# Attention block on one core: maxima through TensorE, bias products on ScalarE, and a reordered first image

## The chip, the cores and the metric

The kernel runs on one core of a Trainium2 chip. Its time is the device time of the program in microseconds, the median of several executions. Engines are TensorE (PE), VectorE (DVE), ScalarE (ACT), GpSimd (POOL) and SyncE (SP, which only issues transfers here). "Granted clock" is the share of TensorE's full clock of 2.4 GHz that it was given: 1.00 or 0.50 (1.2 GHz).

## The reference, cut to what matters

```python
# x: (16, 512, 32, 32) f32; qkv_w: (1536, 512); proj_w: (512, 512)
hn  = group_norm(x, 32 groups) * gamma + beta
qkv = einsum('bchw,oc->bohw', hn, qkv_w) + qkv_b
q, k, v = split(qkv)                      # each b, n=1024, c=512
attn = softmax(q @ k.T / sqrt(512))
out  = einsum('bchw,oc->bohw', attn @ v, proj_w) + proj_b
return x + out
```

## The kernel before

**Folded weights.** q·k is computed as hnᵀ·A·hn with A = WqᵀWk, and projection and value weights are folded into one matrix B. A and B are made once, on TensorE in float32, before the first image. The query and key biases give two vectors (`ta`, `gw`): DVE multiplies each 128x512 weight tile by its bias column and sums the four tiles into `vec` (`tile_sum`, L758 and L759), and TensorE sums over the partitions (L1060). The value bias gives `obias` (16 small matmuls, L1081).

**High and low halves.** Every operand of the large products is split into a float16 high half and a float16 low half (`xh`/`xl`, `ah`/`al`, `bh`/`bl`, ...), and each product is three float16 matmuls (`three`, L962 to L964). ACT makes the high halves, DVE the low ones. Before the split, A and B are scaled by powers of two taken from their largest magnitude: DVE reduces along each row, GpSimd's partition all-reduce takes the maximum over the 128 partitions (L335, L345, L355), and `powers` makes the scale of it.

**Seven products.** Each block product is done in Strassen's way: seven products in the order `ORDER = (1, 6, 5, 7, 2, 4, 3)` instead of eight, with sums of blocks made beforehand (`x_sums`, `a_sums`, `b_sums`) and combined afterwards (`t_part`, `u_part`, `s_part`).

**Stages of an image.** t = A·x in two rows of seven products of six matmuls (84 matmuls of 512 columns), u = x·B in four pairs (168 of 257 columns), s = the scores in four pairs (168 of 512), softmax, and o, the output (eight tiles of 48 matmuls). The statistics of the next images are computed by DVE meanwhile.

**What sets the order.** Each engine has one instruction stream, written out by hand, and waits on semaphores. For the first image TensorE begins only after all four low halves of x (`xlo_done` 4) and row 0 of A's low halves (`a_split` 5); u begins after all five low halves of B (`b_split` 5). The statistics of image 1 stand on DVE between the first and second part of the first score pair (eight `stats`, L585, then `norm_a`).

**Transfers.** SP issues the eight weight tiles of q and k (256 KB each), then image 0 in four pieces (512 KB each), then `proj_w` and the value weights.

Of the kernel before, what the change touches and what calls it, by code (L numbers as in the profile page):

```python
# [7 lines left out]
def attention_block_kernel(nc, x, gamma, beta, qkv_w, qkv_b, proj_w, proj_b, out):  # L8
# [3 lines left out]
    P = 128  # L12
# [13 lines left out]
    FT = 2.0 ** -21  # L26
    US = 2.0 ** -18
# [31 lines left out]
    MB = 7  # L59
# [7 lines left out]
    with ctx:  # L67
# [30 lines left out]
        am4 = sb("am4", [P, CT])  # L98
# [13 lines left out]
        am = sb("am", [P, 3])  # L112
        amr = sb("amr", [P, 3])
        bm = sb("bm", [P, 1])
        bmr = sb("bmr", [P, 1])
# [8 lines left out]
        ta = sb("ta", [P, CT])  # L124
        gw = sb("gw", [P, CT])
# [11 lines left out]

        uh, ul = uu[:, 0, :, :], uu[:, 1, :, :]
        th = top[:, 0:NP, :].bitcast(fp16).rearrange("p a (b n) -> p (a b) n", n=H).rearrange("p (k s) n -> p k s n", k=2)
        tl = top[:, NP:2 * NP, :].bitcast(fp16).rearrange("p a (b n) -> p (a b) n", n=H).rearrange("p (k s) n -> p k s n", k=2)  # L140

# [37 lines left out]
        vrow_in, vcol_full, gm_ready, gmax = sem("vrow_in"), sem("vcol_full"), sem("gm_ready"), sem("gmax")  # L179
        a_max, b_max, a_scale, b_col = sem("a_max"), sem("b_max"), sem("a_scale"), sem("b_col")  # L180
# [7 lines left out]
        am_ready, absmax, bm_ready, bsmax = sem("am_ready"), sem("absmax"), sem("bm_ready"), sem("bsmax")  # L188
# [42 lines left out]
        def _(sp_eng):  # L231
            for o in range(CT):
                sp_eng.dma_start(w_k[:, o, :], w_parts[1][:, o, :]).then_inc(wqk_in[o], 16)
                sp_eng.dma_start(w_q[:, o, :], w_parts[0][:, o, :]).then_inc(wqk_in[o], 16)
            for c in range(CT):
                sp_eng.dma_start(xs[:, c, :], x_d[0][:, c, :]).then_inc(x0_in[c], 16)
            sp_eng.dma_start(w_p, proj_w.rearrange("(t p) c -> p t c", p=P)).then_inc(wp_in, 16)
# [49 lines left out]
        def _(pool):  # L287
# [46 lines left out]
            pool.wait_ge(gm_ready, 1)  # L334
            g.partition_all_reduce(gmr[:, :], gm[:, :], P, bass.bass_isa.ReduceOp.absmax).then_inc(gmax, 1)  # L335
# [8 lines left out]
            pool.wait_ge(am_ready, 1)  # L344
            g.partition_all_reduce(amr[:, :], am[:, :], P, bass.bass_isa.ReduceOp.absmax).then_inc(absmax, 1)  # L345
# [8 lines left out]
            pool.wait_ge(bm_ready, 1)  # L354
            g.partition_all_reduce(bmr[:, :], bm[:, :], P, bass.bass_isa.ReduceOp.absmax).then_inc(bsmax, 1)  # L355
# [13 lines left out]
        def _(act):  # L369
# [48 lines left out]
            def u_first(b, j):  # L418
                wait(act, full["u"], NP * UJ, b, NP * j + 1)
                if j >= 2:  # L420
                    wait(act, ev["u_dve"], PER["u_dve"], b, 5 * (j - 2) + 1)
# [53 lines left out]
            act.wait_ge(vec_ready, 1)  # L475
            for t in range(CT):
                act.wait_ge(set_full, CT + t + 1)
                a.activation(w_pt[:, t, :], bank[(CT + t) % MB][:, :], ACT.Copy).then_inc(wpt_read, 1)
# [7 lines left out]
            act.wait_ge(rs_ready, 1)  # L486
            x_norm(b0, 0)
            act.wait_ge(a_sums, 4)
            act.wait_ge(a_scale, 1)
            a_high(0)  # L490
            x_norm(b0, 1)
            x_high(b0, 0, 0)
            x_high(b0, 0, 1)
            x_high(b0, 1, 0)
            x_high(b0, 1, 1)
            a_high(1)
            for t in range(CT):
                act.wait_ge(set_full, 2 * CT + t + 1)
                a.activation(bt32[:, t, :, 0:CH], bank[(2 * CT + 2 + t) % MB][:, :].rearrange("p (i n) -> p i n", i=2),
                             ACT.Copy).then_inc(bt_read, 1)  # L500
# [8 lines left out]
            def one(b, last):  # L509
                bn = nxt(b)  # L510
                t_first(b, 0)
                t_c11(b, 0)
                t_high(b, 0, 0)
                t_first(b, 1)
                if b[1] == 0:
                    b_high()
# [48 lines left out]
        def _(dve):  # L565
# [68 lines left out]
            def x_low(bn, p, k):  # L634
                f, s = xf(p), slice(0, 3) if k == 0 else slice(3, NP)
                wait(dve, xhi_done, 4, bn, (2 * p + k if bn[1] == 0 else 2 * k + p) + 1)
# [495 lines left out]
```

## Time and profile before

| | us |
|---|---|
| median of three runs | 1926.43 (1926.04 to 1926.51) |
| the profiled execution | 1927.71 |
| its span, first to last instruction | 1926.0 |
| TensorE busy | 1887.9 |
| DVE busy | 1267.1 |
| ACT busy | 896.8 |
| POOL busy | 612.3 |

The profiled execution is 1.28 us above the median, and 1.7 us of it lie outside its span. The page gives busy times and the chain of work that ended last; waits name the instruction whose semaphore came last. Small matmuls and transposes in float32 count as two records each.

### The profile page before, as it was taken

How to read it: one execution, taken by the hardware profiler on the slowest of the kernel's cores; microseconds unless marked ns; L12 is line 12 of the kernel's file. 1: busy time of each engine (PE TensorE's matmuls, PEld its weight loads, DVE VectorE, ACT ScalarE, POOL GpSimd, SP SyncE). 2: the span in 40 equal slices, each digit the busy share in tenths (PEclk: the TensorE clock that was granted, in tenths of full speed). 3: DMA queues.
4: the chain of work that ended last, by engine and by line, in shares of the span. 5: the costliest groups of instructions: out<-in, count | busy, mean ns of one | idle time of the engine just before them, and what ended most of it. 6: DMA issues, size and time to landing. Idle time of an engine off the chain costs nothing.

```text
span 1926.0 us, 25675 instructions
## 1 busy us (share of the span) xinstructions
PE 1887.9 (98%) x9987; PEld 981.6 (51%) x9987; DVE 1267.1 (66%) x2402; ACT 896.8 (47%) x1178; POOL 612.3 (32%) x399
## 2 busy tenths in 40 slices
PE   8799999999999999999999999999999999999999
PEld 4444646446464554646446464554645446464454
DVE  7875666667667575676667657575676666667563
ACT  4444453535446254553535546254553535545251
POOL 1403434143342323433143342323433043341320
PEclk9899999999999999999999999999999999999999
DMA  4035061451605326061351715326062351615224
GB/s 175 23 61 158 15 155 51 72 148 31 161 28 117 103 49 170 6 157 57 66 153 23 164 34 101 118 44 167 9 151 69 66 153 23 163 35 86 90 45 109
DMA packets 350842, 173.67 MB, mean 90 GB/s; under 512 B 274920, under 2 KB 340480, under 8 KB 350720
## 3 DMA queue, kind: packets, MB, share of 16 engines
q1 hardware_dynamic: 350672, 172.02, 36.7%
q8 instruction: 78, 1.28, 0.3%
q14 instruction: 44, 0.36, 0.1%
q10 hardware_dynamic: 48, 0.01, 0.0%
HBM read 71.32 MB, written 33.55 MB: 54 GB/s over the span
## 4 chain that ended last, share of the span: by engine, by line
PE 84%; DVE 11%; issue 2%; ACT 1%; DMA 0%; SPq 0%; POOL 0%; DVEq 0%; ACTq 0%
PE bank L962 28%; PE bank L964 28%; PE bank L963 28%; DVE tmp L703 2%; DVE mid L743 2%; DVE mid L694 1%; DVE tmp L712 1%; ACT tmp L453 1%; DVE tmp L709 1%; DMA xs<-in_x 0%; DVE xl L637 0%; DVE st L585 0%; DVE al L841 0%; DVE bl L879 0%; DVE rinv L737 0%
## 5 line engine op out<-in xcount | busy, mean ns | idle before, releaser
L963 PE MATMUL bank<-ptl,uu 128*128 128x512 f16 x1024 | 388.1, 379 | 0.0
L964 PE MATMUL bank<-pth,uu 128*128 128x512 f16 x1024 | 388.1, 379 | 0.0
L962 PE MATMUL bank<-pth,uu 128*128 128x512 f16 x1024 | 388.1, 379 | 0.0
L962 PE MATMUL bank<-xh,top 128*128 128x512 f16 x896 | 340.6, 380 | 3.6 <-DVE mx L703 2.5
L964 PE MATMUL bank<-xh,top 128*128 128x512 f16 x896 | 340.3, 380 | 0.0
L963 PE MATMUL bank<-xl,top 128*128 128x512 f16 x896 | 340.1, 380 | 0.0
L325 POOL TENSOR_TENSOR top<-top 128x512 f32<-128x512 f32 x30 | 60.9, 2029 | 642.2 <-ACT top L384 642.2
L962 PE MATMUL bank<-bh,xh 128*128 128x257 f16 x896 | 246.0, 275 | 16.2 <-DVE mid L694 11.0
L964 PE MATMUL bank<-bh,xl 128*128 128x257 f16 x896 | 245.3, 274 | 0.0
L963 PE MATMUL bank<-bl,xh 128*128 128x257 f16 x896 | 245.1, 274 | 0.0
L743 DVE SCALAR_TENSOR_TENSOR mid<-tmp,rsc,mid 128x1024 f16<-128x1024 f32 x128 | 179.0, 1408 | 45.6 <-ACT mid L464 45.6
L453 ACT ACTIVATE tmp<-tmp,nbias,esc 128x1024 f32<-128x1024 f32 x128 | 157.9, 1235 | 96.8 <-DVE nbias L733 96.8
L637 DVE TENSOR_TENSOR xl<-top,xh 128x1536 f16<-128x1536 f32 (+1 forms) x64 | 141.5, 2215 | 83.8 <-ACT xh L394 77.0
L309 POOL TENSOR_TENSOR tmp<-tmp 128x512 f32<-128x512 f32 x32 | 40.5, 1266 | 474.9 <-DVE tmp L661 390.1
L319 POOL TENSOR_TENSOR uu<-mid,uu 128x512 f16<-128x512 f32 x128 | 164.2, 1304 | 58.2 <-ACT uu L435 57.4
L962 PE MATMUL bank<-xh,ah 128*128 128x512 f16 x448 | 170.8, 381 | 9.0 <-DVE xl L637 7.6
L694 DVE SCALAR_TENSOR_TENSOR mid<-bank,mid 128x257 f32<-128x257 f32 x320 | 129.9, 422 | 69.1 <-PE bank L964 56.9
L963 PE MATMUL bank<-xl,ah 128*128 128x512 f16 x448 | 170.6, 381 | 0.0
L964 PE MATMUL bank<-xh,al 128*128 128x512 f16 x448 | 170.5, 381 | 0.0
L668 DVE SCALAR_TENSOR_TENSOR top<-tmp,top 128x1536 f16<-128x1536 f32 x64 | 160.6, 2509 | 4.7 <-ACT top L413 4.7
L962 PEld LDWEIGHTS bank<-pth,uu 128*128 128x128 f16 x1024 | 100.3, 98 | 120.7
L964 PEld LDWEIGHTS bank<-pth,uu 128*128 128x128 f16 x1024 | 100.2, 98 | 120.8
(158 smaller groups left out, 2705.7 us busy)
## 6 DMA issues: line engine op xcount, KB each, us to landing
ob<-in_x SPq DMA_DIRECT2D x128, 256.0 KB, 3.5
out<-ob SPq DMA_DIRECT2D x128, 256.0 KB, 3.2
xs<-in_x SPq DMA_DIRECT2D x15, 2048.0 KB, 9.0
pth<-in_L_conv_qkv_w SPq DMA_DIRECT2D x8, 256.0 KB, 4.5
xs<-in_x SPq DMA_DIRECT2D x4, 512.0 KB, 7.7
pth<-mid SPq DMA_TRANSPOSE x128, 3.3
ptl<-mid SPq DMA_TRANSPOSE x128, 3.3
ptl<-in_L_conv_proj_w SPq DMA_DIRECT2D x1, 1024.0 KB, 10.5
```

Source lines behind the costliest of these rows:

```text
L309: g.tensor_tensor(tf[:, 3, :], tf[:, 7, :], tf[:, 2, :], ALU.add).then_inc(t_sum, 1)
L319: g.tensor_tensor(ul[:, j + UJ * h, :].rearrange("p (i n) -> p i n", i=2), uf(j)[:, h, :, 0:CH], uh[:, j + UJ * h, :].rearrange("p (i n) - ...
L325: g.tensor_tensor(f[:, 5, :], f[:, 2, :], f[:, 3, :], ALU.subtract).then_inc(x_sum, 1)
L453: a.activation(srow(j, h), srow(j, h), ACT.Exp, bias=nbias[:, j, h:h + 1], scale=esc[:, 0:1], accum_out=ssum[:, j, h:h + 1]).then_inc(exp_ ...
L637: v.tensor_tensor(xl[:, p, s, :], f[:, s, :], xh[:, p, s, :], ALU.subtract).then_inc(xlo_done, 1)
L668: v.scalar_tensor_tensor(out=tl[:, r, s, :].rearrange("p s n -> p (s n)"), in0=tf[:, s, :].rearrange("p s n -> p (s n)"), scalar=FT, in1=t ...
L694: v.scalar_tensor_tensor(out=dst, in0=src[:, 0:BW], scalar=s, in1=base, op0=ALU.mult, op1=ALU.add).then_inc(ev["u_dve"], 1)
L703: return v.tensor_tensor_reduce(out=dst, in0=a, in1=c, scale=1.0, scalar=-3.0e38, op0=op, op1=ALU.max, accum_out=mx[:, j, h, m:m + 1])
L743: v.scalar_tensor_tensor(out=phl(j, h, 1), in0=srow(j, h), scalar=rsc[:, j, h:h + 1], in1=phl(j, h, 0), op0=ALU.mult, op1=ALU.subtract).th ...
L962: mm(dst, wh, mh, start=(start and k == 0), stop=False, skip_group_check=True)
L963: mm(dst, wh, ml, start=False, stop=False, skip_group_check=True)
L964: ins = mm(dst, wl, mh, start=False, stop=(stop and k == n - 1), skip_group_check=True)
```

## The change

Six edits. (1) The three partition all-reduces of GpSimd go. For gamma and beta, TensorE transposes the two columns, DVE takes the maximum and TensorE spreads it. For A and B a sum of squares over all elements, spread by one matmul with `ones`, takes the maximum's place, and `root_powers` (five DVE instructions instead of four) makes the power of two. B's squares are made by ACT (`Square` with an accumulator). (2) The bias products are made by ACT (`scale=bias`), and GpSimd adds them (six adds of 128x512). (3) SP issues weights and image pieces in the order w0 w1 x0 x1 w2 x2 x3 w3. (4) The first image's low halves are made in six pieces in the order in which TensorE needs them, both rows of sums come before A's low halves, and TensorE waits per product instead of for everything; row 1's halves of A and the last tile of B come later. (5) The 16 matmuls of the output bias move from before the first product to eight after each row of t. (6) Image 1's statistics are spread over the first two score pairs.

```diff
+            weights(0)
+            weights(1)
+            first_image(0)
+            first_image(1)
+            weights(2)
+            first_image(2)
+            first_image(3)
+            weights(3)
...
-            g.partition_all_reduce(gmr[:, :], gm[:, :], P, bass.bass_isa.ReduceOp.absmax).then_inc(gmax, 1)
+            for o in range(1, CT):
+                pool.wait_ge(bias_prod, 2 * o + 2)
...
+                for i in range(2):
+                    g.tensor_tensor(vec[:, i, :], vec[:, i, :], tmp[:, 2 * (o - 1) + i, :],
+                                    ALU.add).then_inc(vec_add if o < CT - 1 else vec_ready, 1)
...
+            act.wait_ge(vcol_ready, 1)
+            for o in range(CT):
+                act.wait_ge(wqk_in[o], 32)
+                for i, (w, bias) in enumerate(((w_k, b_q), (w_q, b_k))):
+                    dst = vec[:, i, :] if o == 0 else tmp[:, 2 * (o - 1) + i, :]
+                    a.activation(dst, w[:, o, :], ACT.Copy, scale=bias[:, o:o + 1]).then_inc(bias_prod, 1)
...
+                a.activation(vec[:, t % 2, :], src[:, :], ACT.Square, accum_out=bsq[:, t:t + 1]).then_inc(b_sq, 1)
...
+            def x0_low():
+                for p in range(2):
+                    dve.wait_ge(xhi_done, p + 1)
+                    v.tensor_tensor(xl[:, p, 0:3, :], xf2[:, p, 0:3, :], xh[:, p, 0:3, :], ALU.subtract).then_inc(x0_lo, 1)
+                dve.wait_ge(xhi_done, 4)
+                for s in (4, 3, 5, 6):
+                    v.tensor_tensor(xl[:, :, s, :], xf2[:, :, s, :], xh[:, :, s, :], ALU.subtract).then_inc(x0_lo, 1)
...
+            def root_powers(dst, src, top_):
+
+                link(v.tensor_single_scalar(s1[:, dst].bitcast(i32), src.bitcast(i32), 1, ALU.logical_shift_right))
+                link(v.tensor_scalar(s0[:, dst].bitcast(i32), s1[:, dst].bitcast(i32), -1.0, float(0x5F3759DF),
+                                     ALU.mult, ALU.add))
+                link(v.tensor_scalar(s1[:, dst], s0[:, dst], top_, None, ALU.mult))
+                link(v.tensor_single_scalar(sc[:, dst].bitcast(i32), s1[:, dst].bitcast(i32), 0x7F800000, ALU.bitwise_and))
+                link(v.reciprocal(si[:, dst], sc[:, dst]))
...
-                    if j == 0 and first:
-                        for i in range(2 * CT):
+                    if first and j == 0:
+                        for i in range(3):
+                            stats(bn, i)
+                    if first and j == 1:
+                        for i in range(6, 2 * CT):
                             stats(bn, i)
                         norm_a(bn)
...
+            X0_AT = {1: 2, 6: 3, 5: 4, 7: 5, 4: 6}
...
+                    if b[1] == 0 and m == 0 and p in (1, 6):
+                        pe.wait_ge(b_split, 3 if p == 1 else 5)
...
+            pe.wait_ge(am_ready, 1)
+            mm(bank[1][:, 0:3 * CT], ones[:, :], amsq[:, :], start=True, stop=True).then_inc(am_full, 1)
...
+            def out_shift(half):
+                pe.wait_ge(bm_read, 1)
+                for t in range(2 * half, 2 * half + 2):
+                    for o in range(CT):
+                        ins = mm(ps_vb[:, t:t + 1], w_pt[:, o, t * P:t * P + P], b_v[:, o:o + 1],
+                                 start=(o == 0), stop=(o == CT - 1))
+                ins.then_inc(vo_full, 1)
...
-                wait(pe, xlo_done, 4, b, 4)
+                wait(pe, xlo_done, 4, b, 0)
```

Three places in the instruction streams show what moves. First DVE at the start, from the maxima of gamma and beta to the statistics of image 0 (`st`). Before:

```order
L773 TENSOR_REDUCE gm<-vcol 128x1 [waits set_step]
L758 TENSOR_SCALAR vec<-pth,vcol 128x512 [waits wqk0_in]
L759 SCALAR_TENSOR_TENSOR vec<-pth,vcol,vec 128x512 [waits wqk1_in,set_step]
L759 SCALAR_TENSOR_TENSOR vec<-pth,vcol,vec 128x512 [waits wqk2_in,set_step]
L585 BN_STATS st<-xs 128x6 [waits x0_in0,set_step]
L593 BN_AGGR mv<-st 128x2 [waits stat_step]
L759 SCALAR_TENSOR_TENSOR vec<-pth,vcol,vec 128x512 [waits wqk3_in]
```

And now:

```order
L820 TENSOR_REDUCE gm<-vcol 128x1 [waits set_step]
L822 TENSOR_REDUCE gmt<-bank 2x1 [waits gm_turned]
L823 TENSOR_SCALAR gmd<-ident,gmt 2x2 [waits set_step]
L826 COPY gmr<-bank 128x2 [waits gmax,set_step]
L834 TENSOR_SCALAR sg<-si 128x1 [waits set_step]
L621 BN_STATS st<-xs 128x6 [waits x0_in0,set_step]
L629 BN_AGGR mv<-st 128x2 [waits stat_step]
L635 COPY mg<-ps_small 128x4 [waits stat_pe]
```

The eight weight tiles are gone from DVE, and the scale of gamma is made before the statistics instead of behind them. Second TensorE, from the product that makes B (`bank<-pth,ptl`) to the first products of the first image. Before:

```order
L1075 MATMUL bank<-pth,ptl 128x512 x15
L1081 MATMUL ps_small<-vcol,pth 128x1 [waits am_ready]
L1081 MATMUL ps_small<-vcol,pth 128x1 x15
L962 MATMUL bank<-xh,ah 128x512 [waits a_split,xlo_done]
L963 MATMUL bank<-xl,ah 128x512
```

And now, with the squares of A's sum ahead of B (`amsq`):

```order
L1127 MATMUL bank<-amsq,ones 128x12 [waits am_ready]
L1133 MATMUL bank<-pth,ptl 128x512 [waits at_read,wpt_read,wv_in]
L1133 MATMUL bank<-pth,ptl 128x512 x15
L997 MATMUL bank<-xh,ah 128x512 [waits x0_lo,a_split]
L997 MATMUL bank<-xh,ah 128x512 [waits x0_lo]
L1043 MATMUL ps_small<-bsq,ones 128x4 [waits b_sq]
L1140 MATMUL ps_small<-vcol,pth 128x1 [waits bm_read]
L1140 MATMUL ps_small<-vcol,pth 128x1 x7
```

The output bias now stands behind the first row of t, and the products wait one by one. Third DVE in the first image, from the low halves of row 0 of A (`al`) to the combination of t (`tmp`). Before:

```order
L845 SCALAR_TENSOR_TENSOR al<-mid,sc,ah 128x4x128 [waits ah_done]
L829 TENSOR_TENSOR top<-top 128x512 [waits xf_done]
L637 TENSOR_TENSOR xl<-top,xh 128x1536 [waits xhi_done]
L637 TENSOR_TENSOR xl<-top,xh 128x2048 [waits xhi_done]
L841 SCALAR_TENSOR_TENSOR al<-ob,sc,ah 128x2x128 [waits ah_done]
L858 TENSOR_REDUCE am<-uu 128x1 [waits bt_read] x4
L646 TENSOR_TENSOR tmp<-bank,tmp 128x512 [waits t_act_evac,t_full]
```

And now:

```order
L879 SCALAR_TENSOR_TENSOR al<-mid,sc,ah 128x4x128
L678 TENSOR_TENSOR xl<-top,xh 128x1536 [waits xhi_done] x2
L681 TENSOR_TENSOR xl<-top,xh 128x2x512 [waits xhi_done]
L681 TENSOR_TENSOR xl<-top,xh 128x2x512 x3
L690 TENSOR_TENSOR tmp<-bank,tmp 128x512 [waits t_act_evac,t_full]
L890 TENSOR_REDUCE bsum<-ps_small 128x1 [waits bm_full]
L875 SCALAR_TENSOR_TENSOR al<-ob,sc,ah 128x2x128 [waits ah_done,set_step]
```

The second half of A's low halves stands behind the scale of B, and B's four maxima are gone.

## Rows read from the trace of the kernel before

**Rows 1.** The page, section 1: busy us (share of the span), instructions.
```profile
PE 1887.9 (98%) x9987; PEld 981.6 (51%) x9987; DVE 1267.1 (66%) x2402; ACT 896.8 (47%) x1178; POOL 612.3 (32%) x399
```
**Rows 2.** Stretches: us, busy of PE, PEld, DVE, ACT, POOL, granted clock, DMA share, GB/s.
```profile
42.80:56.30 13.50, 5.93 (x20) 3.17 (x20) 13.43 (x11) 9.06 (x12) 4.87 (x4) 0.50 0.36 139
76.90:83.60 6.70, 3.99 (x19) 2.83 (x20) 6.52 (x8) 3.99 (x4) 0.35 (x1) 0.51 0.00 0
111.10:114.30 3.20, 3.20 (x9) 1.22 (x8) 1.86 (x9) 0.00 (x0) 0.00 (x0) 0.50 0.00 0
114.50:255.00 140.50, 139.80 (x735) 71.55 (x734) 95.46 (x202) 69.49 (x92) 38.60 (x24) 1.00 0.40 90
```
**Rows 3.** Waits of TensorE, 0 to 130 us: total us, times, longest us.
```profile
PE bank L962 <- DVE xl L637: 7.6, 1, 7.6
PE bank L962 <- DVE bl L883: 5.2, 1, 5.2
...
PE bank L962 <- DVE mx L703: 2.2, 1, 2.2
```
**Rows 4.** The chain that ended last, 0 to 260 us: start us, us, what.
```profile
6.96 8.40 DMA xs<-in_x
...
31.71 2.28 issue
33.99 0.40 POOL amr L345
...
41.56 0.61 DVE top L829
...
44.34 7.74 DVE xl L637 x4
52.08 3.97 DVE al L841 x3
...
58.31 2.39 DVE am L858 x4
...
62.85 0.42 POOL bmr L355
...
65.11 0.23 DVE k L874
...
77.08 2.49 DVE bl L883 x2
...
104.03 4.76 DVE st L585 x8
```
**Rows 5.** Timeline of the preparation: start us, us, engine, line, operation, [idle before <-releaser].
```profile
4.71 12.55 PE L1053 MATMUL bank<-pth 128*128 128x512 f32 x24
...
11.58 5.08 DVE L585 BATCH_NORM_STATS2 st<-xs 128x6 f32<-128x512 f32 x8 [1.16 <-DMA xs<-in_x]
...
23.15 1.28 DVE L621 SCALAR_TENSOR_TENSOR dev<-nt,var 128x4 f32<-128x4 f32 x1
23.15 1.26 POOL L338 TENSOR_TENSOR mid<-ob 128x512 f32<-128x512 f32 x1 [10.89 <-ACT ob L474]
23.48 1.94 PE L1068 MATMUL bank<-ident,ptl 128*128 128x128 f32 x16
...
26.38 13.97 PE L1075 MATMUL bank<-pth,ptl 128*128 128x512 f32 x32 [0.96 <-issue]
...
28.33 2.38 ACT L384 ACTIVATE top<-xs,nb,mv 128x1024 f32<-128x1024 f32 x2 [2.05 <-DVE nb L632]
...
38.97 1.27 DVE L841 SCALAR_TENSOR_TENSOR al<-ob,sc,ah 128x256 f16<-128x256 f32 x3
...
40.19 4.38 PE L1081 MATMUL ps_small<-vcol,pth 128*128 128x1 f32 x32
...
68.00 1.95 ACT L505 ACTIVATE bh<-uu,sc 128x514 f16<-128x514 f32 x3
69.86 2.19 ACT L507 ACTIVATE bh<-mid,sc 128x1028 f16<-128x1028 f32 x2
```

More of the change, by code:

```diff
@@ L26, in attention_block_kernel @@
     FT = 2.0 ** -21
+    TINY = 1e-36
     US = 2.0 ** -18
@@ L419, in u_first @@
                 wait(act, full["u"], NP * UJ, b, NP * j + 1)
+                if b[1] == 0 and j == 0:
+                    act.wait_ge(b_split, 5)
                 if j >= 2:
@@ L474, in _, with b_tile @@
                 a.activation(at32[:, t, :], bank[t % MB][:, :], ACT.Copy).then_inc(at_read, 1)
[L475 to L478, printed above, removed]
+            def b_tile(t):
+                act.wait_ge(set_full, 2 * CT + t + 1)
+                if t >= 2:
+                    act.wait_ge(b_sq, t - 1)
+                src = bank[(2 * CT + 2 + t) % MB]
+                a.activation(vec[:, t % 2, :], src[:, :], ACT.Square, accum_out=bsq[:, t:t + 1]).then_inc(b_sq, 1)
+                a.activation(bt32[:, t, :, 0:CH], src[:, :].rearrange("p (i n) -> p i n", i=2),
+                             ACT.Copy).then_inc(bt_read, 1)
             def a_high(r):
@@ L484, in a_high @@
                 a.activation(ah[:, :, 3:NP, w], af[:, :, :, w], ACT.Copy, scale=sc[:, 0:1]).then_inc(ah_done, 1)
-            act.wait_ge(rs_ready, 1)
             x_norm(b0, 0)
+            for t in range(CT):
+                act.wait_ge(set_full, CT + t + 1)
+                a.activation(w_pt[:, t, :], bank[(CT + t) % MB][:, :], ACT.Copy).then_inc(wpt_read, 1)
+            x_norm(b0, 1)
+            x_high(b0, 0, 0)
             act.wait_ge(a_sums, 4)
@@ L490, in _ @@
             a_high(0)
-            x_norm(b0, 1)
-            x_high(b0, 0, 0)
+            act.wait_ge(vec_full, 1)
+            b_tile(0)
+            x_high(b0, 1, 0)
             x_high(b0, 0, 1)
-            x_high(b0, 1, 0)
             x_high(b0, 1, 1)
[L496 to L500, printed above, removed]
+            b_tile(1)
+            b_tile(2)
             def b_high():
@@ L803, in _ @@
             link(v.tensor_scalar(sg[:, 0:1], si[:, 3:4], si[:, 3:4], SCALE / FT, ALU.mult, ALU.mult))
+            for i in range(2 * CT):
+                stats(b0, i)
+            norm_a(b0)
+            norm_b(b0)
             norm_c(b0)
@@ L928, in one @@
                     s_part(b, j, 3)
+                    if first and j == 0:
+                        stats(bn, 3)
                     s_part(b, j, 4)
@@ L933, in one @@
                     row_max(b, j)
+                    if first and j == 0:
+                        for i in range(4, 6):
+                            stats(bn, i)
                     if not last:
@@ L995, in t_row @@
                           p not in (2, 3), p not in (1, 5)).then_inc(full["t"], 1)
+                    if b[1] == 0 and r == 0 and p == 7:
+                        pe.wait_ge(b_sq, CT)
+                        mm(ps_small[:, 96:96 + CT], ones[:, :], bsq[:, :], start=True, stop=True).then_inc(bm_full, 1)
             def u_pair(b, m):
@@ L1077, in _ @@
                 ins.then_inc(set_full, 1)
-            pe.wait_ge(am_ready, 1)
-            for t in range(CT):
-                for o in range(CT):
-                    ins = mm(ps_vb[:, t:t + 1], w_pt[:, o, t * P:t * P + P], b_v[:, o:o + 1],
-                             start=(o == 0), stop=(o == CT - 1))
-            ins.then_inc(vo_full, 1)
+            def out_shift(half):
[5 more added lines that the diff above has]
+                ins.then_inc(vo_full, 1)
             def one(b, last):
```

154 lines of the change are left out of this document (72 added, 82 removed).

## The prediction

> **What bounds the kernel now.** I read the page first: TensorE is busy for 98% of the span [rows 1], so a microsecond is won or lost only where it stands still or runs at half clock. The stretches show where: from 114.5 to 255 us, one image and more, it is busy 139.80 of 140.5 us at a granted clock of 1.00, so nothing is to be had there and in the images that follow [rows 2]. Ahead of it lie three stretches at 0.50, each behind a wait [rows 2, 3]: 7.6 us for the low halves of x (first product of the first image at 52.1), 5.2 us for the low halves of B (start of u at 79.6, which is where the two rows `bl` end), 2.2 us for a score part. Everything that the change touches lies before 115 us. The chain of waits then says who makes TensorE wait: in order, the transfers, the norm, GpSimd's all-reduce with 2.28 us until it starts, DVE's sums, four low halves of x in 7.74 us, row 1 of A's low halves, B's maxima, a second all-reduce, B's low halves; and in the scores eight statistics in 4.76 us [rows 4]. So the chain to rework is DVE's, and I follow it to the start of u, a second time to the scores.
>
> **Part 1, to the norm (before: 28.2).** The last image piece landed at 6.96 + 8.40 = 15.4 [rows 4]; the same bytes are issued and only the last weight tile is now behind it, so I take 14.1 to 15.4 for the image and 15.4 for the weights. TensorE ran its products over w from 4.71 for 12.55 us [rows 5]; with two small matmuls of some 0.25 us each among them it reaches the group means, now behind the eleventh of sixteen products, at about 16.7, when the tiles it needs are there. DVE loses eight weight tiles but now makes gamma's scale first: ten short instructions at 0.2 us (the pace of its links) behind the third product, so the statistics begin near 11.5 and take 5.08 [rows 5]: 16.6, and 0.4 for the four aggregations. Then the means, four short instructions, the variances, and fifteen short ones: 17.3 + 0.8 + 0.4 + 3.0 = 21.5, if nothing is in the way.
>
> What is in the way is GpSimd. At 23.15 a 128x4 instruction of DVE with two inputs took 1.28 us, the same time as GpSimd's sum that began with it (1.26) [rows 5]; the fifteen from the variances to 28.3, where ACT's `x_norm` starts, took 7 us rather than 3, GpSimd being in most of them. The last two of GpSimd's six new adds run from 16.5 (the last weight tile at 15.4, two ACT products) to 19.0, across the four short ones: they end at 19.2 and not 18.1. A's sums on GpSimd wait for the fourth read of A, about 22.9, so the fifteen run free: norm at **22.8**, 5.4 earlier.
> The Trainium skill (SBUF — State Buffer, section on the two separate sides) calls this an exclusive lock, which a DVE instruction with two SBUF inputs or in a two-port mode takes against GpSimd for a whole instruction; the trace agrees for two inputs. What it says of single-input instructions no row here shows, and it is rival 1.
>
> **Part 2, A's scale (before: 36.0).** The fourth tile of A is read at about 22.9; its maximum takes 0.6 (2.39 for four of the same size [rows 4]) and it ends at 25.2. Three short ones and the squares, the last with a GpSimd sum in its way (0 to 1.3; I take 0.5): 26.5. The all-reduce cost 33.99 + 0.40 − 31.71 = 2.7 us [rows 4]; in its place stand one matmul and one reduction, which the trace of before doesn't have: at least 0.4 (a small matmul and a short instruction), at most 1.2 (with TensorE still in its transposes). I take 0.8. Nine short ones, one more than before for the root: 2.0. Scale at **29.3**, 6.7 earlier.
>
> **Part 3, first product (before: 52.1).** DVE: both sums of x, 2.8 each (41.56 to 44.34), row 0 of A's low halves 2.5 (38.97 to 41.56) [rows 4, 5]: 37.6. Before, four low halves followed (7.74, or 1.08 us for each 1024 columns); now the first product needs two pieces of 1536, 1.65 each: 40.9. TensorE: norm done, 16 transposes (1.94), B from 26.38 before [rows 5]. ACT does `x_norm` (2.38) between the fourth read and the four `w_pt` copies, so B begins at 27.4, 1.0 later, and ends at 41.2 (13.8 of work). The 4.38 us of output bias no longer follow it [rows 5]. First product at **41.3**: 10.8 earlier, and with no pause, so at full clock; before, it was granted half until 56.4 [rows 2]. The next pieces (four of 1.15) end at 42.1, 43.2, 44.4, 45.5, just ahead of products that take six times 512 columns at 2.4 GHz, 1.29 us.
>
> **Part 4, to u (before: 79.6).** TensorE alone: 84 matmuls × 0.215 = 18.1, and the bias, now on its path, 4.4: 63.8. DVE: three parts of t to 47.9 (the third behind the fourth product, 46.5); B's scale, before 63.3 to 65.3 [rows 4], plus a reduction and a root step, 2.5: 50.4; row 1 of A's low halves 2.5 if GpSimd is idle (1.27 for three) and not 3.97 + 2.3 as beside GpSimd [rows 4, 5]: B's sums on GpSimd run 44.3 to 50, so 52.9. TensorE is then through row 0 (50.6) and the first half bias (52.8) and does not wait. ACT makes B's high halves from 50.2 for 4.1 [rows 5] and row 0 of t's for 1.4: 55.7. DVE: low half of t 1.7 to 2.9, three parts of row 1: 60.1; B's low halves 1.9 + 2.49 [rows 4]: three pieces at 62, all at 64.5. The u stage needs three for its first product and five for its second; 64.5 for the second and a little GpSimd in the way give a start near **65.0**: −14.6.
>
> **Part 5, u and the scores.** The u stage ran at half clock for 4.1 of its first us (79.6 to 83.7) [rows 2]; at full clock 2.05 would be saved. But DVE enters it with the same backlog as before (4 us of t before its first part of u), which then holds the third step of the first pair. I take 0.5, between 0 and 2.05. In the scores, DVE did eight statistics between its first and second part; now three (1.8 us). The second part is then ready 1.0 us before TensorE needs it, so the wait of 2.2 (2.4 with the issue) goes, and with it the half clock of 111.0 to 114.4, worth 1.7 [rows 2, 3, 4]: −4.1. The other five statistics lie in DVE's slack, a pair of scores being 9 us on TensorE and 5 on DVE.
>
> Sum: −14.6 − 0.5 − 4.1 = **−19.2**. Against the profiled execution (span 1926.0, 1927.71 in all) that is a span of 1906.8; against the median, 1.28 lower than that execution, 1926.43 − 19.2 = **1907.2 us**. The best case is TensorE without any wait from B to the scores: −15.8 −2.05 −4.1 = −22, 1904.4.
>
> **Rivals.**
> 1. *The lock also holds DVE's single-input short instructions.* Speaks for it: GpSimd is busy in exactly these stretches now (A's sums over A's scale, B's sums over B's scale), before it was idle. Against: no row shows one held. It would cost 1.3 in part 2, 1.7 in part 4 and 0.5 at t's low half: +3.5, 1910.7. The skill's sentence above is this rival.
> 2. *The scores' wait stays*: DVE's slack of 1.0 us there is thin, and a u stage that ends earlier for TensorE than for DVE would eat it. Then part 5 gives nothing: +4.1, 1911.3.
> 3. *The beginning doesn't shorten*: statistics begin behind gamma's round trip through TensorE and GpSimd's adds sit on the norm, so that the norm ends at 28 again and only parts 3 to 5 are won: +5.4, 1912.6. Against it: the 7 us that 15 short instructions took were GpSimd's A sums, which wait for reads at 22.9.
> 4. *Slower.* TensorE gets stretches of only small work at the preparation's end (22.3 to 27.4) and behind each row of t; before, it fell to half clock at 42.8 while it did just the output bias (40.2 to 44.6), and needed until 56.4 to return [rows 2, 5]. If it were held at 1.2 GHz from B to u, 13.8 + 18.1 us more would be paid: −19.2 + 31.9 = +12.7, 1939. It decides from 38 us at half clock on. Against: the same small work lay ahead of 26.38 before, without a fall. One fall of 3.4 us costs 1.7 and is in my range.
>
> **Chances.** Forecast 0.62 (its own range 1904.4 to 1910), rival 1 0.16, rival 2 0.07, rival 3 0.08, slower 0.03, and 0.04 for gains eaten up to nothing. A run of this kernel tells apart about 0.2%, 3.9 us. Faster by over 0.2%: 0.93 (forecast, rivals 1 to 3); within: 0.04; slower: 0.03. The range takes the forecast, rivals 1 and 2 and most of rival 3: 1903.5 to 1913.
>
> **What the new profile would show.** Right: the norm's `nb` near 22.8, the first 512-column float16 product near 41.3 at a clock of 1.00, start of u near 65, no wait for `mx` in the first scores, and 114.5 to 255 as now. Wrong: short DVE instructions of 1.2 us in A's or B's scale (rival 1); 0.50 in the stretch from 41 to 65 (rival 4, or its small form); TensorE waiting for a piece of `xl` between products, or for `al` of row 1 behind the first half bias, which would say that DVE and not TensorE sets the t stage, and that part 4 is too short.

## The result, and the profile after

The changed kernel took 1911.34 us in the median of six executions (1909.41 to 1914.27), the kernel before beside it 1926.47 (1926.04 to 1926.96): a ratio of 0.9923 [0.9910, 0.9935], 15.1 us less. The profiled execution is the lowest of the six, 1909.41 with a span of 1907.6; that is 18.4 below the span of 1926.0 before. So two things are to be explained: where the 18.4 come from, and why the medians differ by 15.1 only. The second is in part a matter of which executions were profiled: before, one that lay 1.2 above its median of 1926.47; now, the lowest, which lies 1.9 below its median.

The page's busy times of the changed kernel, which answer to [rows 1]:

```profile
PE 1882.5 (99%) x9994; PEld 979.8 (51%) x9994; DVE 1253.6 (66%) x2396; ACT 902.3 (47%) x1194; POOL 623.1 (33%) x402
```

Its stretches, cut at its own stages (start, rows 0 and 1 of t, start of u, rest of u and the first scores, steady state; columns as in [rows 2]):

```profile
8.70:42.70 34.00, 32.57 (x105) 16.19 (x104) 28.33 (x77) 23.27 (x33) 11.96 (x10) 1.00 0.50 186
42.80:64.00 21.20, 21.05 (x114) 11.31 (x112) 18.90 (x35) 11.30 (x17) 12.55 (x8) 1.00 0.15 50
64.00:76.80 12.80, 9.79 (x87) 8.24 (x88) 10.10 (x16) 6.50 (x11) 6.27 (x6) 1.00 0.01 1
76.80:110.00 33.20, 32.98 (x198) 19.06 (x196) 26.44 (x57) 18.24 (x31) 9.02 (x7) 1.00 0.17 33
110.00:255.00 145.00, 144.45 (x756) 73.44 (x754) 99.52 (x204) 74.61 (x95) 48.22 (x28) 1.00 0.42 95
```

The three stretches at a granted clock of 0.50 are gone. TensorE stands still for 1.4 us in the first stretch (two short waits) and for 3.0 from 64.0 to 76.8; elsewhere it is full. Its waits over 0 to 130 us, which answer to [rows 3]:

```profile
PE bank L997 <- DVE mid L738: 1.7, 2, 1.4
PE bank L997 <- DVE bl L909: 1.6, 1, 1.6
PE bank L1127 <- DVE amsq L849: 0.8, 1, 0.8
PE ps_small L1086 <- DVE mv L629: 0.6, 1, 0.6
```

The 7.6 for `xl`, the 5.2 for `bl` and the 2.2 for `mx` have become 0, 1.6 and 0; 1.7 for `mid`, a step of u, stand where 0.2 did. The timeline of the start, which answers to [rows 5], DVE first, then TensorE:

```profile
10.90 0.16 DVE L826 COPY gmr<-bank 128x2 f32<-128x2 f32 x1 [2.87 <-PE bank L1104]
12.57 0.23 DVE L833 TENSOR_SCALAR betx<-vcol,sc 128x4 f32<-128x4 f32 x1
13.09 4.84 DVE L621 BATCH_NORM_STATS2 st<-xs 128x6 f32<-128x512 f32 x8
23.59 0.16 DVE L668 TENSOR_TENSOR nb<-nt,betx 128x4 f32<-128x4 f32 x1
26.68 1.26 DVE L849 TENSOR_TENSOR amsq<-amx 128x12 f32<-128x12 f32 x1
28.42 0.17 DVE L852 TENSOR_REDUCE asum<-bank 128x3 f32<-128x12 f32 x1 [0.48 <-PE bank L1127]
30.32 0.23 DVE L857 TENSOR_SCALAR amx<-amx,sc 128x4 f32<-128x4 f32 x1
```

```profile
7.18 3.29 PE L1109 MATMUL bank<-pth 128*128 128x512 f32 x4
28.39 13.97 PE L1133 MATMUL bank<-pth,ptl 128*128 128x512 f32 x32
42.35 0.38 PE L997 MATMUL bank<-xh,ah 128*128 128x512 f16 x1
51.55 1.84 PE L1140 MATMUL ps_small<-vcol,pth 128*128 128x1 f32 x16
53.53 0.39 PE L997 MATMUL bank<-xh,ah 128*128 128x512 f16 x1
```

Read down DVE: the norm ends at 23.75 (before 28.24), A's scale (the last row) at 30.55 (before 36.03). TensorE goes from B into the first product without a pause at 42.35 (before 52.14), starts u at 64.41 (79.61) and the scores at 86.67 (100.54). The rest of the span from there is 1820.93 (1825.46). So of the 18.4 us, 13.87 were won up to the start of the scores and 4.53 from there on. (The small vectors, with which all work begins, landed at 4.90 here and at 4.51 before: 0.4 of loss that isn't the change's.)

### The profile page after: what moved, and what is told of

Its sections match the earlier page's. It is cut to its first block, busy times and chain, and to the rows that moved or that the text cites. A ratio compares the mean times of both kernels' runs of the same rounds, so it can differ in the third digit from the quotient of the medians.

```text
span 1907.6 us, 25698 instructions
## 1 busy us (share of the span) xinstructions
PE 1882.5 (99%) x9994; PEld 979.8 (51%) x9994; DVE 1253.6 (66%) x2396; ACT 902.3 (47%) x1194; POOL 623.1 (33%) x402
## 3 DMA queue, kind: packets, MB, share of 16 engines
q8 instruction: 78, 1.28, 0.3%
## 4 chain that ended last, share of the span: by engine, by line
PE 87%; DVE 9%; issue 2%; ACT 1%; DMA 0%; DVEq 0%; ACTq 0%
PE bank L997 29%; PE bank L999 28%; PE bank L998 28%; DVE tmp L747 2%; DVE mid L787 2%; DVE mid L738 1%; ACT tmp L473 1%; DVE tmp L756 1%; PE bank L1133 1%; DVE tmp L753 1%; PE bank L1109 0%; DVE st L621 0%; DVE rinv L781 0%; DVE top L712 0%; DVE zmax L774 0%
## 5 line engine op out<-in xcount | busy, mean ns | idle before, releaser
L673 DVE TENSOR_TENSOR xl<-top,xh 128x1536 f16<-128x1536 f32 (+1 forms) x60 | 133.7, 2228 | 83.5 <-ACT xh L412 76.9
```

The source lines that it names most:

```text
L673: v.tensor_tensor(xl[:, p, s, :], f[:, s, :], xh[:, p, s, :], ALU.subtract).then_inc(xlo_done, 1)
```

## The experiments

The kernels were timed in three groups, each on another chip and with the kernel before beside it: the first four rows (before: 1927.19), the next four (1927.62) and the last three (1926.52). The changed kernel itself was timed in the first group only, so its distance to versions of the other groups is less sure than distances within a group. "Start of s" is TensorE's first score matmul, and "behind the small vectors" counts from TensorE's first matmul, which waits for them to land.

| kernel | median (lowest to highest) | ratio to before [interval] |
|---|---|---|
| changed kernel again | 1912.08 (1909.06 to 1914.06) | 0.9918 [0.9904, 0.9931] |
| statistics together | 1913.20 (1912.76 to 1916.88) | 0.9931 [0.9919, 0.9944] |
| weights first | 1910.40 (1909.77 to 1911.37) | 0.9911 [0.9897, 0.9924] |
| wait for all pieces | 1915.98 (1913.96 to 1919.72) | 0.9941 [0.9925, 0.9956] |
| a quarter of the bias | 1909.04 (1908.97 to 1912.35) | 0.9908 [0.9893, 0.9923] |
| filled waits | 1910.09 (1908.90 to 1911.23) | 0.9909 [0.9895, 0.9924] |
| statistics first | 1908.75 (1908.27 to 1909.31) | 0.9903 [0.9888, 0.9917] |
| the same, B's low halves earlier | 1909.70 (1908.96 to 1910.21) | 0.9908 [0.9891, 0.9924] |
| A's all-reduce back | 1919.05 (1917.68 to 1922.71) | 0.9962 [0.9950, 0.9975] |
| statistics first, u's wait filled | 1908.59 (1908.44 to 1909.32) | 0.9907 [0.9892, 0.9922] |
| statistics first, again | 1908.90 (1908.80 to 1910.18) | 0.9909 [0.9896, 0.9923] |

### The changed kernel again

No edit.

> The changed kernel again, unaltered, for its spread: its six executions gave 1909.4 to 1914.3 us, before's 1926.0 to 1927.0. Theory A: TensorE's clock falls in some executions in the short stretches of waits and one-column matmuls (23 to 28, 51 to 53, 62 to 67, 70 to 72 us of the span), each fall costing up to 1.7 us: then spans lie at 1907.6 plus 0 to 5, and the span is longer where the mean granted clock is lower. Rival B: the spread is in the transfers or elsewhere, and goes with no clock: spans between 1907.6 and 1912.4 at a clock of 1.000. Median 1909.5 to 1914 under both.

The execution that was profiled is a longer one, with a span of 1912.1, and so shows what differs between two executions of one program. Stretches of it (columns as above):

```profile
18.00:28.00 10.00, 7.90 (x25) 3.94 (x23) 6.47 (x29) 2.43 (x5) 0.93 (x1) 0.83 0.08 31
65.00:75.00 10.00, 8.43 (x51) 6.08 (x51) 9.69 (x11) 4.36 (x4) 2.61 (x3) 0.72 0.01 2
```

Two falls of the clock that the first profile doesn't have. The first stands behind a wait of 2.10 for `mv`, which was 0.60 there. The timelines of DVE and of GpSimd tell why that wait grew:

```profile
12.99 0.78 DVE L832 TENSOR_SCALAR gamx<-vcol,sc 128x4 f32<-128x4 f32 x1
13.80 1.19 DVE L833 TENSOR_SCALAR betx<-vcol,sc 128x4 f32<-128x4 f32 x1
15.03 0.21 DVE L834 TENSOR_SCALAR sg<-si 128x1 f32<-128x1 f32 x1
15.27 4.84 DVE L621 BATCH_NORM_STATS2 st<-xs 128x6 f32<-128x512 f32 x8
20.15 0.42 DVE L629 BATCH_NORM_AGGREGATE mv<-st 128x2 f32<-128x12 f32 x4
```

```profile
12.48 2.48 POOL L356 TENSOR_TENSOR vec<-vec,tmp 128x512 f32<-128x512 f32 x2 [1.59 <-ACT tmp L497]
```

Here GpSimd's adds began at 12.48 and held the two 128x4 instructions, each until one add had ended; in the first profile these two were done (12.57 + 0.23) when the adds began at 13.08. The statistics start 2.2 later (1.5 of it from these two), TensorE stands 1.5 longer for them, and the clock falls behind it. The difference of 4.5 in the two spans is then: start of work 0.17, from there to the first product 3.55 (41.00 against 37.45), from there to the start of s 1.01 (45.33 against 44.32), the rest −0.23. Of the 3.55, 1.5 are the longer wait, 0.5 lie in TensorE's work ahead of it, and 1.7 are the fall (from the matmul of the means to the start of B it takes 11.63 against 9.94). So Theory A, falls that come in some executions, holds for 2.7 of the 4.5 us; most of the rest is the race with GpSimd, which needs no fall. That the longer wait makes the fall is not shown: the profiles of weights first and of wait for all pieces, below, have 1.6 us of it and no fall there. The race is common: in eight of the eleven profiles of this section a short instruction between gamma's maximum and the statistics is held, and takes 0.58 to 1.19 us where it takes 0.15 to 0.23 otherwise.

### Statistics together

```diff
                     if first and j == 0:
-                        for i in range(3):
+                        for i in range(2 * CT):
...
```

> Only edit 6 undone: all eight statistics of image 1 and their aggregation behind the first part of the first score pair. By my part 5: TensorE waits 2.2 us for mx again and the clock is at 0.50 for about 3.4 us behind it, so the profile's start of o is 4.1 us later, and the time is 3 to 5 us above the changed kernel's. Rival (the statistics lie in slack anyway): within 1 us of it.

The wait for a score part is back in its list of TensorE's waits:

```profile
PE bank L989 <- DVE mx L747: 2.2, 1, 2.2
```

From the start of s to the end it took 1824.76, 3.8 more than the 1820.93 of the changed kernel, and 3.7 more in the lowest time (1912.76 against 1909.06). In the profile this edit alone carries what the prediction gave it, 4.1. The medians don't show it: 1913.20 is only 1.1 above the changed kernel's 1912.08 beside it, where 3 to 5 were expected, as two of the changed kernel's four executions beside it are longer ones (1913.98 and 1914.06).

### Weights first

```diff
-            weights(0)
-            weights(1)
-            first_image(0)
...
+            for o in range(CT):
+                weights(o)
+            for c in range(CT):
+                first_image(c)
```

> Only the transfers' order undone (eight weight tiles, then the image). The last image piece lands near 15.2 us instead of about 14, but DVE's statistics only begin at 13.1 and reach that piece at 16.7, so by my part 1 nothing is lost: first product of t at 42.4 plus or minus 0.3, and GpSimd's last two adds end earlier (before 16 instead of at 19.5). Rival: the order carries part of the gain, the statistics wait, and the first product is 1 us or more later.

The median is 1.7 below that of the changed kernel beside it, within the spread of both (they overlap). In its profile the small vectors landed at 6.31, 1.4 later than in the changed kernel's, and the first product came 38.11 behind them against 37.45; a short instruction of 0.15 was held for 1.11 by GpSimd's adds on the way, as in the section above. The order of the transfers carries nothing that these runs can tell.

### Wait for all pieces

```diff
-            X0_AT = {1: 2, 6: 3, 5: 4, 7: 5, 4: 6}
+            X0_AT = {1: 6}
```

> TensorE waits for all six low halves of x before the first product, as before, with everything else as changed. By parts 3 and 4: the first product moves from 42.4 to the end of the pieces, 46.8, with an idle stretch of 4.4 us and half clock for up to 3.4 us behind it; the scale of B, behind the fourth product, is 4 to 6 us later, and with it row 1 and the start of u: start of u's second product at 70 to 73 instead of 66.8, time 3.5 to 6 us above the changed kernel's. Rival: DVE sets the start of u and TensorE's early start is idle gain: less than 1 us.

```profile
PE bank L997 <- DVE xl L681: 4.5, 1, 4.5
```

The first product came at 48.98, 43.42 behind the small vectors, 5.97 more than in the changed kernel. The wait for `xl` is 4.5 of that, as expected; 1.0 is a longer wait for `mv` (1.6 against 0.6), which isn't this edit's. The median is 3.9 higher, in the range of 3.5 to 6 that was expected. Taking x in pieces is worth about that much.

### A quarter of the bias

```diff
-                    for o in range(CT):
+                    for o in range(1):
...
```

> Leaves out 12 of the 16 matmuls of the output bias (the bias in the output is then incomplete), 2.8 of their 3.7 us. My part 4 put them on TensorE's path: then the start of u's second product is 2 to 3 us earlier than 66.8 and the time 2 to 3 us lower. Rival, from the changed kernel's trace (row 1 of t begins at 53.53, when A's low halves are ready at 53.4; u's second product waits 1.56 us for B's): DVE sets both, the bias lies in gaps; start of u's second product at 66.8 plus or minus 0.3 behind the same first matmul, time within 1 us of the changed kernel's.

Its timeline of TensorE, at the row of t that follows and at u:

```profile
51.18 0.50 PE L1140 MATMUL ps_small<-vcol,pth 128*128 128x1 f32 x4
53.16 0.39 PE L997 MATMUL bank<-xh,ah 128*128 128x512 f16 x1 [1.48 <-DVE al L875]
62.33 0.50 PE L1140 MATMUL ps_small<-vcol,pth 128*128 128x1 f32 x4
64.04 0.28 PE L997 MATMUL bank<-bh,xh 128*128 128x257 f16 x1 [1.21 <-DVE bl L905]
```

What the bias no longer takes, TensorE waits: 1.48 for `al` of row 1 and 1.21 for `bl`. From the first product to the start of s it is 44.32, to the hundredth what it is with the whole bias. The 3.7 us of bias (1.84 twice) lie in gaps that DVE leaves. The median alone would have said otherwise: at 1909.04 it is 2.3 to 3.0 below the changed kernel's, which is what was expected if the bias were on the path. But the lowest times, 1908.97 against 1909.06 and 1909.41, differ by 0.1 to 0.4, and three of its four executions are of the short kind.

### Filled waits

```diff
+                        if p == 6:
+                            dense(13, free(b, ("u", m, p)))
                         pe.wait_ge(b_split, 3 if p == 1 else 5)
...
```

`dense` issues so many matmuls of 256 float16 columns; the same is done with 9 ahead of the group means and 7 ahead of A's squares.

> Three waits of TensorE (for the group means at 18, for A's squares at 27, between the first and second product of u at 65) filled with 9, 7 and 13 matmuls of 256 float16 columns whose result is overwritten; nothing else changed. Theory A (the clock falls in some executions behind these waits): no fall at these places any more, spread of the executions under 1.5 us (5 in the changed kernel), median 1908 to 1910, lowest not below 1907 as the fill saves no wait. Rival (the start of the program, where the first transfers land between 4.9 and 6.3 us, makes the spread): spread and median as before, 1909 to 1914 and about 1911.5.

The granted clock is 1.00 in all four executions, and their times lie within 2.3 us (under 1.5 was expected) where the changed kernel's lie within 5. The clock is the stronger sign: the times of the weights-first version, without any fill, lie within 1.6. The stretch that was 0.83 above:

```profile
18.00:28.00 10.00, 9.49 (x56) 6.68 (x55) 7.61 (x34) 5.04 (x8) 3.81 (x5) 1.00 0.10 36
```

The first product lies 38.59 behind the small vectors, 1.1 more than in the best case, but this isn't the fill's price. TensorE still waits 0.51 for `mv` behind the fill, and the fill ahead of A's squares ends (28.26 + 0.93) just as they do (27.93 + 1.27). The statistics began 9.32 behind the small vectors against 8.19, since `betx` was held for 1.12 by GpSimd's adds. The fill takes away the falls, not the race.

### Statistics first

```diff
             link(v.tensor_tensor(prod[:, :], b_q, b_k, ALU.mult))
+            for i in range(4):
+                stats(b0, i)
             dve.wait_ge(gmax, 1)
...
```

> The first four statistics of image 0 stand before the wait for gamma's maximum instead of behind gamma's scale. In the changed kernel DVE idles 1.65 + 2.87 us there and TensorE waits 0.6 to 2.1 us for the aggregation. If this head (part 1) sets the first product, the norm ends 1 to 2 us earlier, the wait for mv goes, B starts 0.8 to 1.5 us earlier and the time falls by 1 to 2.5 us, more in executions in which the clock fell there. Rival: TensorE's own products, or A's squares behind GpSimd's sum, set the start of B: less than 0.5 us.

```profile
8.93 2.50 DVE L621 BATCH_NORM_STATS2 st<-xs 128x6 f32<-128x512 f32 x4 [0.54 <-DMA xs<-in_x]
13.00 1.16 DVE L835 TENSOR_SCALAR betx<-vcol,sc 128x4 f32<-128x4 f32 x1
14.45 2.48 DVE L621 BATCH_NORM_STATS2 st<-xs 128x6 f32<-128x512 f32 x4
```

Four statistics now fill the time in which DVE stood still for gamma's maximum. `betx` is held for its 1.16 even so, but the wait for `mv` is down to 0.25, and the first product comes 36.44 behind the small vectors. The median is 1.3 below that of the filled waits beside it.

### B's low halves earlier

On top of the last one, three of B's low halves go ahead of the first low half of t on DVE, and the second half of the bias goes ahead of the last product of row 1.

```diff
+                if first:
+                    b_low(0)
                 t_low(b, 0, 0)
...
```

> As e7, and three of B's five low halves stand in DVE's wait before t's first low half, and the second half of the output bias before the last product of row 1. If DVE's chain sets the start of u, the second product of u comes 1 to 1.5 us earlier than in e7 and does not wait, and the clock does not fall there: time 1 to 3 us under e7, 1906 to 1908.5. Rival: GpSimd's sums take the lock meanwhile (three low halves cost 3.1 to 4 us beside it, not 2.0) and the parts of row 1 come later, so that it is won and lost again: within 0.5 us of e7.

```profile
56.03 3.44 DVE L908 SCALAR_TENSOR_TENSOR bl<-uu,sc,bh 128x514 f16<-128x514 f32 x2
59.39 2.82 DVE L712 SCALAR_TENSOR_TENSOR top<-tmp,top 128x1536 f16<-128x1536 f32 x1
```

The wait for `bl` is gone and 1.93 for `tmp` stands in its place; in GpSimd's company these two halves took 1.7 each and t's low half 2.82, against 1.76 in the changed kernel. The start of s lies 45.01 behind the first product, 0.7 later than without, with a fall of the clock behind that wait (0.50 from 65 to 67). The median, 1909.70, is 0.95 above the statistics-first version beside it, where 1 to 3 less was expected, or with the rival the same within 0.5. DVE is the bound of this stretch: its order chose where TensorE waited.

### A's all-reduce back

```diff
-            mm(bank[1][:, 0:3 * CT], ones[:, :], amsq[:, :], start=True, stop=True).then_inc(am_full, 1)
+            g.partition_all_reduce(asum[:, :], asl[:, :], P, bass.bass_isa.ReduceOp.add).then_inc(am_full, 1)
...
```

> The changed kernel, but A's sums of squares are spread over the partitions by GpSimd's all-reduce again (with add for maximum, on a 128x3 tile that DVE reduces first) and no longer by the matmul with ones. It prices the part of the change that is named first. Theory A, the matmul took the place of a round trip that DVE waited for: in the kernel before, DVE stood 2.72 us for the all-reduce. GpSimd here also has A's last sum to do, to 29.25, so DVE resumes near 31.3 instead of 28.4 and everything of DVE behind it comes 2.9 later: A's scale at 33.4, the first product near 45.2 although TensorE, which no longer waits 0.8 for the squares, ends B near 41.5. TensorE then waits 3.7 for a low half of x, and a fall to half clock there adds 1.7. Median 2.9 to 4.6 above the changed kernel's 1911.3 to 1912.1: 1914.5 to 1916.5. Rival B, the scale of A isn't on the path because TensorE's B (14 us) covers it: no wait behind B, first product 0.8 earlier, and the time is that of the changed kernel or 0.8 less.

Its timelines of GpSimd and of DVE:

```profile
27.70 1.28 POOL L366 TENSOR_TENSOR mid<-ob,mid 128x512 f32<-128x512 f32 x1
34.66 0.43 POOL L368 PARTITION_ALL_REDUCE asum<-asl  x1 [5.68 <-issue]
```

```profile
27.69 0.17 DVE L854 TENSOR_REDUCE asl<-amsq 128x3 f32<-128x12 f32 x1
35.12 0.15 DVE L857 TENSOR_SCALAR s<-asum 128x1 f32<-128x1 f32 x1 [7.27 <-POOL asum L368]
36.71 0.23 DVE L861 TENSOR_SCALAR amx<-amx,sc 128x4 f32<-128x4 f32 x1
```

```profile
PE bank L1001 <- DVE xl L681: 6.7, 1, 6.7
```

Theory A had the right mechanism and less than half of the size. Not 2.9 us but 6.4 lie between the two kernels' DVE chains (A's scale ends at 36.94 against 30.55; 6.2 if both are counted from the small vectors), and TensorE waits 6.7 for `xl`. The all-reduce's input was ready at 27.86, yet it started at 34.66, 5.68 us after the end of GpSimd's last sum. The traces of the kernel before show the same distance for A and for B:

```profile
26.94 1.28 POOL L343 TENSOR_TENSOR mid<-ob,mid 128x512 f32<-128x512 f32 x1
55.85 1.25 POOL L353 TENSOR_TENSOR mid<-uu,mid 128x512 f32<-128x512 f32 x1
62.85 0.41 POOL L355 PARTITION_ALL_REDUCE bmr<-bm  x1 [5.75 <-issue]
```

28.22 to 33.99 [rows 4] is 5.77, and 57.10 to 62.85 is 5.75. In both, the input came later than the sum's end, at 31.71 and 60.88. The first all-reduce of the kernel before, for gamma and beta, fits less well: its input was ready at 5.39, and it started 9.23 behind GpSimd's last instruction:

```profile
11.89 0.37 POOL L335 PARTITION_ALL_REDUCE gmr<-gm  x1 [9.23 <-issue]
```

The Trainium skill (GPSIMD Engine Reference, section on instruction dispatch) says that the first call to a freshly loaded GpSimd kernel pays a code load of about 6 us, with no instruction in the profile. The three distances agree with the size, and they show it each time that ordinary sums had come between, not only once; that it is a code load is not shown here. A's scale ended at 36.94 here, 0.9 later than before the change (0.3, counted from the small vectors): with A's all-reduce kept, none of the earlier norm would have reached A's scale. The kernel loses 7.0 to 7.7 us of median against the changed kernel's 1911.34 and 1912.08, about half of the whole gain. Rival B is out.

### The wait in u filled, and statistics first again

```diff
+                        if p == 6:
+                            dense(13, free(b, ("u", m, p)))
```

> The version with image 0's first four statistics ahead of the wait for gamma's maximum (1908.75 when it was measured), and in addition 13 matmuls of 256 float16 columns into a free bank between the first and the second product of u, in the 1.57 us in which TensorE waits for the last low halves of B. Their results go nowhere. In that version's profile the clock fell to half at 66.18, at the end of this wait, for 3.4 us. Theory A, a fall behind a short wait costs 1.7 us and comes only when TensorE had stood still just before: no fall at 66, each execution at 1905.5 to 1907 of span, median 1907.0 to 1908.0, thus 1 to 1.7 less than the same kernel without fill beside it, and a smaller spread. Rival B, DVE holds the u stage anyway (it enters it with a backlog), so the 1.7 us of the fall were hidden behind the waits for DVE's parts: no fall, but the same time within 0.5.

> The version with the four statistics ahead of the wait for gamma's maximum once more, unchanged, as the measure for the kernel with the filled wait on the same chip. Theory A (statistics first gains because DVE no longer stands still for the round trip of gamma's maximum through TensorE): 1908.3 to 1909.3 again, 2.5 to 3.5 below the changed kernel. Rival B (the low time was a matter of the chip or of that call): 1910 to 1912.

The same stretch behind the wait for `bl`, first in the statistics-first kernel's first profile, then in the one with the fill:

```profile
66.20:69.60 3.40, 3.40 (x17) 2.41 (x18) 3.40 (x5) 1.86 (x2) 0.00 (x0) 0.52 0.00 0
```

```profile
66.20:69.60 3.40, 3.40 (x30) 2.79 (x30) 3.40 (x5) 2.25 (x3) 0.00 (x0) 1.00 0.00 0
```

With the fall there 17 matmuls, without it 30. And yet from the first product to the start of s it is 44.31 (with it), 44.30 (filled) and 44.30 (the repeat, which was neither filled nor had a fall). With the fall TensorE no longer waits 1.4 for DVE's `mid` at the next step: it is only slower at getting to where it would stand. Rival B is right, a single fall in u costs nothing; the profiles of weights first and statistics together have one too, and both take 44.31. The 0.3 us between the medians, 1908.59 and 1908.90, are not told apart by these runs. The repeat confirms the statistics-first version, 1908.75 and 1908.90, 2.4 to 3.3 us below the changed kernel (of another group) and 17.6 below the kernel before beside it.

## Why the prediction was right, and where it was off

The forecast was 1907.2 with a range of 1903.5 to 1913.0; the median of 1911.34 lies in the range, 4.1 above the forecast and above the 1910 at which the range of the forecast proper ended. Its sum, −19.2 in the profiled execution, came out at −18.4. The chain was the right one: each of its parts was won where the prediction said. But a time near 1911 is also what it gave for rival 2 (1911.3) and nearly what it gave for rival 1 (1910.7), and neither happened at that size; only the profile tells that. And some of the agreement is luck, parts 4 and 5 above all.

- **Part 1, norm at 22.8: 23.75.** "The statistics begin near 11.5" failed: they began at 13.09. The ten short instructions took their 2 us, but from 10.90 on and not from 9.5, as the 11.5 implies. DVE stood 1.65 and 2.87 us for gamma's round trip, because TensorE's small matmuls stand in its queue behind products over w, two of which took 3.29 us there (such a product counts as two records too, so four of 0.82; in B, 32 records took 13.97, 0.44 each). Why the first ones are that slow, at a granted clock shown as 1.00, stays open. The statistics-first kernel removes the wait. The first half of rival 3 is this: statistics behind the round trip; its second half, a norm at 28, didn't come.
- **Part 2, A's scale at 29.3: 30.55.** Counted from the norm, 6.5 us were forecast and 6.8 came. `amsq` took 1.26 where I took the lock at 0.5 of its 0 to 1.3, and this also held TensorE by 0.8, which put B at 28.39 (forecast 27.4). "The all-reduce cost 2.7 us" is what DVE waited before; what the edit avoids is 6.4, by the run with it back. The forecast stands in spite of this, because it added the new chain up by itself (0.8 for the matmul and the reduction; from the squares' end to the reduction's it was 0.65) and didn't subtract a price of the old one.
- **Part 3, first product at 41.3 and no pause: 42.35, no pause.** The miss is B's start. The pieces of x held nothing back; the run that waits for all of them lost 3.9.
- **Part 4, u near 65.0: 64.41 for the first product of u, 66.81 for the second.** The step "the bias, now on its path, 4.4" and "TensorE … does not wait" was wrong: DVE sets this stage, and row 1 began when its `al` was there (52.20 + 1.28, first matmul at 53.53). The prediction had worked out DVE's chain beside TensorE's and taken the later one, which saved the sum. Even so, that chain was too short: all of B's low halves were there at 66.75 and not at 64.5. Of these 2.25, 1.2 lie ahead of the low halves of B (row 1's third part ended at 61.33 and not at 60.1) and 1.0 in them: the first three, priced at 1.9, took 3.10 beside GpSimd's sums (57.43 to 63.14):

```profile
61.25 3.10 DVE L905 SCALAR_TENSOR_TENSOR bl<-uu,sc,bh 128x514 f16<-128x514 f32 x3
```

That 64.41 lies near 65.0 is luck: 65.0 was meant for both products, and the second came 1.8 later than that. The warning at the prediction's end, that DVE sets the t stage, is what happened.

- **Part 5, −0.5 and −4.1.** From the first product to the start of s the forecast was 44.1 (65.0 − 41.3 and then 20.4), and it is 44.32: two errors that cancel. u itself did not get shorter but longer, 22.26 from its first product to s against 20.93, +1.3 for −0.5, because its second product waited 1.56 for `bl` (and a later step 1.4 for `mid`), while its first came 0.6 early. The scores gave 4.53, and 3.8 by the run that undoes them; so rival 2 is out.
- **Rival 1, single-source instructions in the lock: true for some.** `gwc` (128x4) took 0.87 in the middle of GpSimd's last B sum, `gamx` and `betx` 0.78 and 1.19 in the longer execution; the 128x1 ones beside GpSimd kept to 0.15 and the statistics to 0.61. It cost 0.6 in the profiled execution (the kernel before had 0.29 for `gwc`, with GpSimd idle), not 3.5. In the longer one it cost 2.5, for there an instruction of A's scale was held as well, the one in which the prediction had looked for it:

```profile
31.97 1.18 DVE L809 TENSOR_SCALAR s<-s 128x2 int32<-128x2 int32 x1
```

- **The median, 4.1 above the forecast.** 0.9 are the sum's (1909.41 against 1908.5 for the profiled execution). 1.28 come from taking the kernel before's profiled execution down to its median, though the new kernel's profile need not lie that far above its own; it lay 1.9 below, which is the rest. "One fall of 3.4 us costs 1.7" was priced as an uncertainty of the range, when falls and the race with GpSimd are a part of the median: the spans of the six executions run from 1907.6 to 1912.4, the longest two at a mean granted clock of 0.997. The clock isn't all: of two at 0.999, one took 1907.6 and one 1910.8. At the start the fall of the execution compared above cost its 1.7, and with the longer wait ahead of it 3.55; in u a single one costs nothing, and one twice as long 1.0. Rival 4, half clock from B to u, didn't come in any profile.

Open is what makes the clock fall in one execution and not in another behind the same wait of 1.56 to 1.57 us in u: both cases stand in the profiles of the same program.

## What to carry to other kernels

A chain should be timed on the engine that does it: here both the path and the price of the bias changed sides as soon as DVE, and not TensorE, was followed. The price of an operation that is taken out is not the wait that it caused: ask what it would cause once the work ahead of it comes earlier, since an all-reduce that hides 5.7 us behind other work shows them as soon as that work shrinks. Where a wait of a microsecond or two stands on a bound engine, look at several executions before naming one number. Independent work put ahead of the wait (here, four statistics) takes the wait away; fill only keeps the clock up behind it. And where two stretches are added up, check each against the trace: a sum that fits can hide two errors.

## What the runs showed of the hardware

- GpSimd's all-reduce begins 5.68 to 5.77 us after the end of ordinary sums on GpSimd, three times of three; the first of the program began 6.50 after its input and 9.23 after GpSimd's last instruction. Its own record is 0.4 us.
- A sum that runs on GpSimd also holds single-source DVE instructions of 128x4 from SBUF to SBUF (0.58 to 1.19 us for 0.23) and one of 128x2 (1.18 for 0.17), not those of 128x1 (0.15) and not the statistics (0.61). A 128x1 instruction with two sources was held for 1.11 and 1.16 (weights first, wait for all pieces). The Trainium skill (VectorE: DVE Perf Modes, section on what auto-detection checks) puts a single-source instruction with both sides in SBUF and an even outermost dimension into the two-port mode; the held forms agree, and so does the 0.22 of the 128x4 instruction at 26.23 that reads PSUM while GpSimd ran.
- The start of work varies between executions: in the eleven profiles whose transfers are issued in the changed order, the small vectors landed between 4.90 and 5.56. With the weights first, they landed at 6.31 in its one profile and at 4.51 in that of the kernel before.
- Behind the same wait of 1.56 to 1.57 us, TensorE's clock fell to 0.50 in one profile of a program and stayed at 1.00 in another. What a fall of 3.4 us costs depends on who sets the pace there: 1.7 us at the start, nothing in u.
